# Explicit values with heads in column halves, one tile's bias terms by accumulating DMAs, and own order and semaphores for PSUM banks 6 and 7

## What was changed

The values of a pair are made explicitly (V0 to V3: 13 tiles of the context times Wv). The product with the probabilities has the values as the stationary operand: each head fills 64 columns of the array and writes 64 partitions of bank 6, and the two heads' matmuls alternate in one instruction stream. Its result comes out turned, so the transposes OT and the products VO and Y go; one product with Wo (O) replaces them, and the division by the row sums is done there, on VectorE. To that end the units of a pair run as head 0 and head 1 of the first query tile, then of the second. ScalarE computes the ReLU of the first query tile alone, and copies the values and the queries out of PSUM. For the second tile VectorE makes max(dist, knot) * slope in one operation, and GpSimd issues two accumulating DMAs of 800 and 801 columns that add it to the running bias; each half's DMA waits for that half's DMA before. A linear part of the bias and a constant are added once per step. Banks 6 and 7 each get their own order of tasks and their own pair of semaphores, ScalarE and VectorE split the context into its two parts in place of GpSimd, and the loop over pairs within a step is unrolled.

```diff
+HALVES = ((0, 800), (800, T))
...
-MIDDLE = [("PV", "VO", "Q"), ("PV", "QK"), ("PV", "OT"), ("PV", "Y")]
...
+    "MIDDLE": (("Q",), ("V3", "PVb"), ("O",), ("PVa",)),
...
+    "MIDDLE": (("V2",), ("QK",), ("V0",), ("V1",)),
...
 # GpSimd
+            def add_term(s, u):
+                pool.wait_ge(made, s * HID + u + 1)
+                apart(pool)
+                for i, (lo, hi) in enumerate(HALVES):
+                    if not (isinstance(u, int) and u == 0):
+                        pool.wait_ge(added[i], 16 * (s * CHAINED + u))
+                        apart(pool)
+                    nc.gpsimd.dma_start(nb_next[:, BY_DMA, lo:hi], relu[:, u % 2, BY_DMA, lo:hi], accum_op=ALU.add
+                                        ).then_inc(added[i], 16)
...
 # TensorE
-            def unit_pv(s, u, k, number, bank, of_step):
...
-                    last = mat(psum[:, bank, 0:P], probT[0:m, k % 2, t, :], ctxN[0:m, of_step, t, :],
-                               start=(t == 0), stop=(t == TT - 1))
...
+            def both_pv(s, u, n, p, tiles):
...
+                for t in tiles:
                     m = rows_of(t)
+                    for h in range(2):
+                        last = mat(psum[h * HD:(h + 1) * HD, 6, 0:P], value[0:m, p % 2, t, h * HD:(h + 1) * HD],
+                                   probT[0:m, h, t, :], start=(t == 0), stop=(t == TT - 1))
...
+                elif name == "O":
+                    pe.wait_ge(wo_ld[p % 2], 32 * (s * (PAIRS // 2) + (p // 2 + 1)))
                     for ft in range(FT):
+                        last = mat(ps[:, ft * S:(ft + 1) * S], outT[:, ft, :],
+                                   wo[:, p % 2].rearrange("p h d -> p (h d)"), start=True, stop=True)
...
+                elif name[0] == "V":
...
+                    for i, t in enumerate(tiles_of(int(name[1]))):
+                        last = mat(ps[:, i * P:(i + 1) * P], ctxT_in[:, t * P:(t + 1) * P], wpair[:, p % 2, 2, :],
+                                   start=True, stop=True)
...
 # ScalarE
-                fun(relu[:, buf], slot, ACT.Relu, bias=coef[:, 1, bass.ds(n, 1)],
-                    scale=coef[:, 0, bass.ds(n, 1)]).then_inc(relu_done, 1)
+                fun(relu[:, buf, tiles], slot[:, tiles], ACT.Relu, bias=neg_knot[:, bass.ds(n, 1)]
+                    ).then_inc(relu_done, 1)
...
+                    bias_relu((s + 1) * HID + u, k % 2, dist[:, (s + 1) % 2], slice(0, 1))
...
+                    elif k == 1:
+                        value_copy("V2", number("V2", kind, q, p), p)
+                    elif k == 3:
+                        value_copy("V0", number("V0", kind, q, p), p + 1)
...
 # VectorE
+            def make_term(n, buf, slot):
+                v.tensor_scalar(relu[:, buf, BY_DMA, :], slot[:, BY_DMA], knot[:, bass.ds(n, 1)],
+                                slope[:, bass.ds(n, 1)], ALU.max, ALU.mult).then_inc(made, 1)
...
+                elif name == "O":
...
+                            last = v.scalar_tensor_tensor(out=xcur[:, ft], in0=ps[:, (2 * ft + h) * P:(2 * ft + h + 1) * P],
+                                                          scalar=rinv[:, 2 * ft + h:2 * ft + h + 1], in1=before,
+                                                          op0=ALU.mult, op1=ALU.add)
...
-            def unit_norm(s, u, k, number, bank, parity):
...
-                v.tensor_scalar(On[:, parity, k, :], psum[:, bank, 0:P], rinv[:, k:k + 1], None, ALU.mult
-                                ).then_inc(mm_copied, 1)
...
-                    bias_term(*term, [0], out)
+                    bias_term(*term, p == 0 and k == 0, [0], nb_cur if closes else nb_next)
...
+                    if u >= 2:
+                        for i in range(2):
+                            dve.wait_ge(added[i], 16 * (s * CHAINED + (u - 1)))
+                            apart(dve)
+                    make_term(*term, slot)
...
-                    bias_term(*term, [1], out)
...
-    nc = bacc.Bacc("TRN2", target_bir_lowering=False, num_devices=1)
+    nc = bacc.Bacc("TRN2", target_bir_lowering=False, num_devices=1, dynamic_dma_scratch_size=4096)
```

More of the change, by code:

```diff
@@ L37, with flat, kind_of, table @@
 BIG = 3.0e38
-START = ["XN1", "Q0", "QK0"]
-OPENING = [(None, "VO", "Q"), (None, "QK0"), ("PV",), ("PV",)]
-MIDDLE = [("PV", "VO", "Q"), ("PV", "QK"), ("PV", "OT"), ("PV", "Y")]
[L48 to L53, removed]
-AHEAD = 2
[L59 to L65, removed]
+FIRST = ("XN1", "XN2", "V3", "H0", "H1")
+BANK6 = {
+    "OPENING": (("Q",), ("V3",), (), ("PVa",)),
+    "MIDDLE": (("Q",), ("V3", "PVb"), ("O",), ("PVa",)),
+    "SIXTH": (("Q",), ("V3", "PVb"), ("XN1", "O"), ("PVa",)),
+    "SECOND": (("XN2", "Q"), ("V3", "PVb"), ("H0", "O"), ("H1", "PVa")),
+}
+BANK7 = {
+    "OPENING": (("V2",), ("QK",), ("V0",), ("V1",)),
+    "MIDDLE": (("V2",), ("QK",), ("V0",), ("V1",)),
+    "SIXTH": (("V2",), ("QK",), ("V0",), ("V1",)),
+    "SECOND": (("V2",), ("QK",), ("V0",), ("Y", "V1")),
+}
+def flat(slots):
+    return [name for slot in slots for name in slot]
+AHEAD = 2
+KIND = {0: "MIDDLE", 1: "SECOND", 6: "SIXTH"}
+ORDER = (2, 3, 4, 5, 6, 7, 0, 1)
+def kind_of(p):
+    return KIND.get(p, "MIDDLE")
+def table(bank, started):
+    size = {kind: len(flat(slots)) for kind, slots in bank.items()}
+    opened = started + size["OPENING"] + size["MIDDLE"]
+    at, n = {}, 0
+    for p in ORDER:
+        at[p], n = n, n + size[kind_of(p)]
+    return {"started": started, "second": started + size["OPENING"], "opened": opened, "turn": n, "at": at}
+IN6, IN7 = table(BANK6, 2), table(BANK7, 3)
+def number(name, kind, q, p):
+    bank, inside = (BANK6, IN6) if name in flat(BANK6[kind]) else (BANK7, IN7)
+    i = flat(bank[kind]).index(name)
+    if q is None:
+        return (inside["second"] if p else inside["started"]) + i
+    return q * inside["turn"] + (inside["opened"] + inside["at"][p] + i)
+BY_DMA = 1
+CHAINED = HID - 1
+LINE_PAIR = 3
+TINY = 1e-20
 FIRST_BATCH = 0
@@ L69, with turn_of, pair_of @@
 CHAIN_SA = 3 + 4
-CHAIN_STEP = 2 * 4 + 1
-def task_number(s, local):
-    return OPENED + s * TASKS + local
+CHAIN_STEP = 2 * 4 + 1 + 1 + 1 + PAIRS
 def opening(emit):
[L81 to L109, removed]
+    emit(0, 0, "OPENING", None)
+    emit(0, 1, "MIDDLE", None)
+def turn_of(s, emit):
+    for p in ORDER:
+        emit(s if p >= AHEAD else s + 1, p, kind_of(p), s)
+def pair_of(name, p):
+    if name in ("Q", "QK", "V0", "V1"):
+        return p + 1
+    if name in ("PVb", "O"):
+        return p - 1
+    return p
 def weights_row(s, p):
@@ L299, in _, with load_wo @@
             sp.wait_ge(x_written, B)
+            sp.dma_start(kept, xs[:].rearrange("p b t d -> p (b t d)")).then_inc(x_kept, 16)
             sp.wait_ge(dist_ld, 16)
             sp.dma_start(dist[:, 1], f_tiles[1]).then_inc(dist_ld, 16)
+            def load_wo(half, row):
+                for h in range(2):
+                    k = slice(h * HD, (h + 1) * HD)
+                    sp.dma_start(wo[k, half, h, :], d["wo"][row, k]).then_inc(wo_ld[half], 16)
+            sp.wait_ge(wo_zero, 1)
             for p in range(2):
                 sp.dma_start(wpair[:, p], d["wpair"][p]).then_inc(w_ld[p], 16)
+                load_wo(p, p)
             def load_ctxT(s):
                 sp.dma_start(ctxT_in[:], d["ctxT"][s % B]).then_inc(ctxT_ld, 16)
[L308 to L313, removed]
             def load_ffn(s):
@@ L319, in load_ffn, with pair @@
                 sp.dma_start(bf2[:], d["bf2"][layer].to_broadcast([P, D])).then_inc(ffn_ld, 16)
-            def load_weights(s, p, number, half):
-                sp.wait_ge(mm, number + 1)
+            def pair(s, p, kind, q):
+                sp.wait_ge(six, number("V3", kind, q, p) + 1)
                 apart(sp)
-                sp.dma_start(wpair[:, half], d["wpair"][weights_row(s, p)]).then_inc(w_ld[half], 16)
+                sp.dma_start(wpair[:, p % 2], d["wpair"][weights_row(s, p + 2)]).then_inc(w_ld[p % 2], 16)
+                if p == PAIRS - 1:
+                    sp.wait_ge(ctxT_split, s + 1)
+                    apart(sp)
+                    load_ctxT(s + 1)
+                elif p == 4:
+                    sp.wait_ge(made, HID * s + 1)
+                    apart(sp)
+                    sp.wait_ge(relu_done, HID * (s + 1))
+                    apart(sp)
+                    sp.dma_start(dist[:, s % 2], f_tiles[(s + 2) % B]).then_inc(dist_ld, 16)
+                elif p == 0:
+                    sp.wait_ge(term_done, HID * (s + 1) + 3)
+                    apart(sp)
+                    sp.dma_start(maskb[:], d["mask"][(s + 2) % B].to_broadcast([P, T])).then_inc(mask_ld, 16)
+                if kind != "OPENING":
+                    sp.wait_ge(six, number("O", kind, q, p) + 1)
+                    apart(sp)
+                    load_wo((p + 1) % 2, weights_row(s, p + 1))
@@ L328, in _ @@
             load_ctxT(0)
-            load_ctxN(0, 0)
             load_ffn(0)
[L332 to L335, removed]
+            opening(pair)
```

(65 more changed lines are left out.)

435 lines of the change are left out of this document (256 added, 179 removed).

## The program it belongs to

```python
def _attention(x, src, dist, bias, Wq, Wk, Wv, Wo, Wth, bth, Wto, bto):
    q = jnp.einsum('bfd,dnh->bfnh', x, Wq) * H ** (-0.5)
    k = jnp.einsum('btd,dnh->btnh', src, Wk)
    v = jnp.einsum('btd,dnh->btnh', src, Wv)
    hbias = jax.nn.relu(dist[..., None] @ Wth + bth)      # 32 hidden terms
    qs_bias = (hbias @ Wto + bto)[..., 0]
    logits = jnp.einsum('btnh,bfnh->bnft', k, q)
    logits = logits + bias + qs_bias[:, None]
    w = jax.nn.softmax(logits, axis=-1)
    out = jnp.einsum('bnft,btnh->bfnh', w, v)
    return jnp.einsum('bfnh,nhd->bfd', out, Wo)
for i in range(L):                                        # 4 layers
    y = _attention(_norm(x), encoder_outputs, ...)
    x = x + y
    y = jax.nn.relu(_norm(x) @ Wf1[i] + bf1[i]) @ Wf2[i] + bf2[i]
    x = x + y
```

## The kernel as it stood

| | us |
|---|---|
| median of three runs | 4571.66 |
| lowest and highest | 4567.23, 4577.43 |
| the profiled execution: own time | 4565.76 |
| the profiled execution: span | 4563.9 |
| TensorE busy | 4236.8 (93%) |
| TensorE weight loads busy | 4007.8 (88%) |
| VectorE busy | 4061.5 (89%) |
| ScalarE busy | 3514.8 (77%) |
| GpSimd busy | 165.6 (4%) |

### Its profile

How to read it: one execution, slowest core, us unless ns; L and a number is a source line. 1 busy time by engine, 2 the same in 40 slices (tenths; PEclk the granted TensorE clock), 3 DMA queues, 4 the chain that set the end, 5 groups by cost and what they waited for, 6 DMA issues and landing times.

```text
span 4563.9 us, 92970 instructions
## 1 busy us (share of the span) xinstructions
PE 4236.8 (93%) x30529; PEld 4007.8 (88%) x30529; DVE 4061.5 (89%) x6810; ACT 3514.8 (77%) x4023; POOL 165.6 (4%) x80
## 2 busy tenths in 40 slices
PE   5769999999999999999999999999999999999978
PEld 4659989898999989898989999898989999898974
DVE  6779989898998989898998989898989989898987
ACT  5658878787877878787878878787878778787861
POOL 0000000000000000000000000000000000000000
PEclk8679999999999999999999999999999999999989
DMA  1011000011001010100101010000101010101000
GB/s 54 1 50 41 20 30 27 30 34 33 31 20 47 17 44 13 39 27 30 34 18 45 20 44 20 30 27 30 34 25 39 20 44 20 31 26 39 25 30 24
DMA packets 73581, 138.14 MB, mean 30 GB/s; under 512 B 7549, under 2 KB 41038, under 8 KB 73166
## 3 DMA queue, kind: packets, MB, share of 16 engines
q1 hardware_dynamic: 73166, 132.96, 9.0%
HBM read 132.42 MB, written 0.52 MB: 29 GB/s over the span
## 4 chain that ended last, share of the span: by engine, by line
issue 74%; PE 11%; POOL 3%; DVE 3%; DMA 2%; SPq 0%; DVEq 0%; POOLq 0%; ACT 0%
PE banks L570 3%; PE banks L596 3%; PE banks L428 2%; DMA ctxT_in<-in_ctxT 2%; POOL ctxT L406 1%; POOL sd L397 1%; POOL ctxT L404 1%; DVE prob L975 1%; PE banks L554 1%; DVE nb_next L820 1%; PE banks L549 0%; PE banks L526 0%; PE banks L542 0%; PE banks L529 0%; DVE hT L949 0%
## 5 line engine op out<-in xcount | busy, mean ns | idle before, releaser
L820 DVE SCALAR_TENSOR_TENSOR nb_next<-relu,negc,nb_next 128x1601 f32<-128x1601 f32 x1038 | 1999.1, 1929 | 5.1
L689 ACT ACTIVATE relu<-dist,coef 128x3202 f32 (+1 forms) x552 | 1692.9, 3067 | 101.8 <-DVE nb_next L820 43.0
L596 PE MATMUL banks<-ctxN,probT 128*128 (+2 forms) x13468 | 1588.6, 275 | 0.0
L596 PEld LDWEIGHTS banks<-ctxN,probT 128*128 128x128 f32 (+1 forms) x13468 | 1545.2, 192 | 0.0
L570 PE MATMUL banks<-ctxT,qk_sb 128*128 (+1 forms) x6240 | 1356.6, 368 | 78.0 <-issue 49.8
L570 PEld LDWEIGHTS banks<-ctxT,qk_sb 128*128 128x128 f32 x6240 | 1164.6, 195 | 144.7 <-issue 116.0
L732 ACT ACTIVATE prob<-prob,nm 128x1601 f32<-128x1601 f32 x520 | 850.5, 1635 | 514.3 <-DVE nm L975 511.4
L744 ACT ACTIVATE probT<-banks 128x512 f32<-128x512 f32 (+1 forms) x2076 | 940.9, 505 | 263.0 <-PE banks L428 259.5
L428 PE MATMUL banks<-ident,prob 128*128 128x128 f32 (+1 forms) x6939 | 948.3, 275 | 52.0 <-ACT nb_cur L711 39.3
L428 PEld LDWEIGHTS banks<-ident,prob 128*128 128x128 f32 (+1 forms) x6939 | 817.0, 142 | 88.6 <-ACT prob L700 41.5
L975 DVE CUSTOM_DVE_ANT_0 prob<-banks,nb_cur 128x1200 f32<-128x1200 f32 x520 | 729.5, 1403 | 80.6 <-PE banks L570 71.2
(11 more groups left out here) (128 smaller groups left out, 2208.3 us busy)
## 6 DMA issues: line engine op xcount, KB each, us to landing
wpair<-in_wpair SPq DMA_DIRECT2D x132, 320.0 KB, 2.9
dist<-in_fside SPq DMA_DIRECT2D x18, 1601.0 KB, 7.9
maskb<-in_mask SPq DMA_DIRECT2D x19, 800.5 KB, 4.1
ctxT_in<-in_ctxT SPq DMA_DIRECT2D x17, 800.5 KB, 4.5
ctxN<-in_ctx SPq DMA_DIRECT2D x17, 768.0 KB
wf<-in_wf SPq DMA_DIRECT2D x34, 256.0 KB, 2.8
dist<-in_wexp SPq DMA_DIRECT2D x8, 256.0 KB, 2.6
bf<-in_bf SPq DMA_DIRECT2D x17, 64.0 KB, 4.0
```

What stands on the lines that cost most here:

```text
L596: last = mat(psum[:, bank, 0:P], probT[0:m, k % 2, t, :], ctxN[0:m, of_step, t, :], start=(t == 0), stop=(t == TT - 1))
L689: fun(relu[:, buf], slot, ACT.Relu, bias=coef[:, 1, bass.ds(n, 1)], scale=coef[:, 0, bass.ds(n, 1)]).then_inc(relu_done, 1)
L820: last = v.scalar_tensor_tensor(out=out[:, ft, :], in0=relu[:, buf, ft, :], scalar=negc[:, bass.ds(n, 1)], in1=start, op0=ALU.mult, op1=AL ...
```

## Timing with the edit

Change in run time: +2.7%.

| | before | after |
|---|---|---|
| median of three runs, us | 4571.66 | 4694.76 |
| lowest and highest, us | 4567.23, 4577.43 | 4684.47, 4703.62 |
| span of the profiled execution, us | 4563.9 | 4682.7 |
| TensorE busy, us | 4236.8 | 4014.4 |
| VectorE busy, us | 4061.5 | 3537.6 |

The kernel became slower: the ratio is 1.0267, with an interval of 1.0229 to 1.0306. The forecast was 4210 us. All three engines have less work than before, TensorE 222 us less, and yet the span is 119 us longer: the time went into waits and into matmuls at a lower clock.

A forecast was written before the change was run, and what follows sets the result against it. The prediction took TensorE to bound the cross-attention at 31.0 us per pair, falling to about 27.0 us. Allowing for uneven units it expected 28.2 us: 2.8 x 130 = 364 us less, 4210 us, within 4030 to 4620 us.

The forecast's parts named there:

- the forecast's range: Whole kernel: the predicted time was 4210 us, within 4030 to 4620 us; the chance of a faster kernel was 0.72.
- The halves of the two heads run side by side: TensorE's product, 104 half-filled passes per pair: 12.3 us becomes about 6.1 us, taken as the likelier case.
- VectorE and ScalarE follow, at about 24.5 and 24 us per pair: Per pair, VectorE falls from 29.0 to about 24.5 us, ScalarE from 27.3 to about 24 us.
- The work is uneven over the four units: Pair length: with uneven units, 28.2 us per pair was expected instead of 31.0, with TensorE at about 27.0 us.
- The accumulating DMAs are hidden in a unit of 7 us: Bias DMAs: 0.82 MB per unit, about 4 us plus issue, fits a unit of 7 us with one unit of slack.
- There are 130 pairs, so 1 us per pair is worth 130 us: Scaling from one head pair, a steady stretch of 31.0 us, to the whole kernel of 130 pairs.
- a TensorE that goes to about 27.0 us: TensorE per pair: from 31.0 to about 27.0 us if the two heads' halves run side by side.
- the sum: TensorE per pair: values, Wo product, less OT, Y and VO, net 2.1 us added; product 12.3 to about 6.1 us.
- the forecast's 2.8 us per pair: Pair length: 28.2 us instead of 31.0, times 130 pairs, 364 us less for the kernel.

## Review

### Why the prediction was wrong

The change made the kernel 2.7% slower (4571.66 to 4694.76 us) where 4210 us was forecast. **The main cause is one wait that the new order of bank 6 created.** In each head pair TensorE stands at the values of the last 65 keys (V3) until ScalarE has copied the queries out of the same bank. That copy is queued behind an exponential and two copies, and V3 is queued ahead of scores that need neither. The wait is 333 us in all, 2.6 us per pair. After 72 of the 130 waits the granted clock then fell (to 0.59 in one such stretch, where the next scores took 3.98 us instead of 2.42 us), which cost another 98 us. With the copy put ahead of the exponential, and nothing else changed, the kernel took 4343.59 us: 351 us less than the changed kernel and 4.9% below the kernel before. That is inside the forecast's range, but still 134 us above the forecast.

Point by point:

- *The halves of the two heads run side by side, so the product takes about 6.1 us per pair instead of 12.3 us.* Right. The 52 matmuls of a query tile took 3.28 us, 6.6 us per pair. With the same matmuls issued head after head they took 5.35 us and the kernel 5173.51 us. Whether the weight loads or the multiplications of the two halves overlap was not separated. The Trainium skill, TensorEngine Tiling (Array Packing), section "Key Properties", says that different tiles of the array can load weights and multiply in parallel; the two orders agree with it. Under "Theoretical Speedup" it gives up to 2 times for a dimension of 64 or less; here 52 passes took 3.28 us where they took 6.1 us over all columns, 1.9 times.
- *VectorE and ScalarE follow, at about 24.5 and 24 us per pair.* The sums were about right: VectorE is busy 22.9 to 24.7 us in an ordinary pair of 30.4 us, ScalarE 22.0 us.
- *"The work is uneven over the four units, so I expect 28.2 us per pair instead of 31.0."* This is the step that failed. It went from busy sums to a pair's length with an allowance of 1.2 us for unevenness, put the waits between the queues at nothing, and did not follow their order. The changed kernel's ordinary pair takes 28.9 us, 26.5 us of work and 2.4 us around the wait at V3, and 30.4 us where the clock falls behind the wait. The change's code had the order: V3 next after Q in bank 6 and ahead of the scores, the query copy last in ScalarE's unit.
- *That the slow scores are the clock*, which the forecast left out, was tested by filling the wait with matmuls whose results are not used. The scores then took 2.44 us at a clock of 1.00, and the kernel 4586.07 us, 109 us less for more work. With the accumulating DMAs left out instead, 66 of the 130 waits were still followed by slow scores.
- *The accumulating DMAs are hidden in a unit of 7 us.* Nearly right. Leaving them out took 79 us from the changed kernel and 84 us from the one with the early copy, where an ordinary pair kept its 26.5 us. They land in 4.0 and 5.8 us, not about 4 us, and are not the main cause. They do lengthen TensorE's stand at the head of its loop over the steps, 82.1 us in the changed kernel, 45.0 us in the same without the DMAs, and 49.8 us in the kernel before.
- *"There are 130 pairs, so 1 us per pair is worth 130 us", on a pair of 31.0 us and a TensorE that goes to about 27.0 us.* Wrong in size. In the kernel before, an ordinary pair took 29.2 us, as two neighbouring starts of the same product show (below the list). With the early copy it took 26.5 us, and TensorE was busy all the time in both. So TensorE's work fell by 2.7 us and not by 4.0 us. The product saved 5.7 us instead of 6.2 us, and the sum had no term for the eight changes per pair between full and halved columns, each with a gap of about 0.17 us ahead of the weight loads, an estimated 1.4 us; no run separates these parts. That 2.7 us comes near the forecast's 2.8 us per pair is luck: the allowance for unevenness stood in for what the sum had too much.
- *That every pair is like the ordinary one* is the other thing that is wrong there. Four of the eight pairs of a step are longer, because norms, the feed-forward and the change of the step's bias and context fall there. A step took 254.0 us before, 259.9 us after the change and 238.8 us with the early copy, in the mean of 15. Against the kernel before, with the early copy, four ordinary pairs gave 4 x 2.7 = 10.8 us less, the other four 4.4 us together instead of 11. The change puts new work on VectorE there (four operations of about 1.9 us per step), and TensorE waits for it: with the early copy 3.7 us for V3's copy in a step's first pair. Leaving one of those operations out took 64 us from that kernel.
- *The stretch before the steps* was left out of the sum. VectorE now works out the terms' slopes and knots there, and the load that TensorE's first matmul waits for is issued behind that: the matmul starts at 34.0 us instead of 24.3 us. The self-attention ends later still, and the first load of the context, behind it, is issued at 315.8 us instead of 296.5 us. VectorE comes to the first step's mask at 331.3 us instead of 308.2 us, 23 us of the loss.

The starts of one product in two neighbouring ordinary pairs of the kernel before:

```profile
2472.86 1.02 PE L529 MATMUL banks<-q_sb,wpair 128*128 128x512 f32 x2
2502.05 1.02 PE L529 MATMUL banks<-q_sb,wpair 128*128 128x512 f32 x2
```

A small operation that VectorE's queue runs once in each of the 16 steps, with its first and last start, in the kernel before, after the change and with the early copy:

```profile
L994 DVEq FUSED_REGOPS  x16: 46/46/46, 549.4 to 4360.2; - x16
```

```profile
L1132 DVEq FUSED_REGOPS  x16: 46/46/46, 569.9 to 4468.6; - x16
```

```profile
L1132 DVEq FUSED_REGOPS  x16: 46/46/46, 546.4 to 4128.9; - x16
```

So against the kernel before: a step went from 254.0 to 259.9 us, 16 x 5.9 = 94 us, and 23 us more came ahead of the steps, together 117 of the 119 us by which the span grew. The gain on the engines was there, and the wait and the clock behind it, 431 us together, turned it into a loss. With the query copy early, V3 later in a step's first pair and TensorE's steps written out, the kernel took 4211.38 us, 7.9% below the kernel before. That it meets the forecast's 4210 us is chance: it holds edits that the forecast did not have in mind.

### What to carry to other kernels

When engines' busy sums fall, the forecast of a pipeline is not finished: for each buffer that is shared by several tasks, follow who must empty it, what stands ahead of that on the emptying engine's queue, and what stands behind the next writer on its own queue. A task that frees a shared buffer belongs early in its engine's order, and a task that waits for the buffer belongs behind work that doesn't need it. Price a wait on TensorE with the clock that can fall behind it (here after 72 of 130 waits), take the length of a stage from several repetitions of it, and count those that are not ordinary.

### What the runs showed of the hardware

- A wait of 2.15 us on TensorE can be enough for the clock to fall: in one pair the next 4.2 us ran at a granted clock of 0.59. But of 82 such waits only 40 were followed by slow scores; what decides it stays open. A run of matmuls without use in place of the wait kept the scores at full speed in all 130 pairs. The Trainium skill, TensorE: Matmul & The Clock Gate, section "Why this matters for your kernels", also says that idle gaps between bursts of matmuls bring the lower clock back; the gaps it warns of are longer than 2.15 us, and here the rows decide.
- A long loop on TensorE costs at its head: with the early query copy 15 jumps back, each with a stand of 5.0 to 5.6 us with nothing waited for, and slow scores after each (4.37 us instead of 2.42 us). Seven jumps instead of 15 took 51 us, none 48 us more, and without the accumulating DMAs each stand was shorter, 48.8 instead of 81.3 us in all. In every stand one 16 KB packet of instructions starts, 2.3 to 2.6 us in with the DMAs and at most 1.0 us in without them. The Trainium skill, Runtime: NRT & Kernel Launch, section "Instruction fetch mechanics", says that a branch taken out of the fetched window has to fetch its target by DMA. The packets in the stands agree with that; the trace doesn't name the engine that they are for.
- Changing between full and halved columns leaves a small gap ahead of the weight loads: 0.17 us before those that follow a piece of the product, and 114.9 us in all before those of the product. In the kernel before, the weight loads of the transposes followed those of the product without such a gap.
